# Masks of the second attention written ahead by narrow matmuls, and two small steps moved from VectorE to GpSimd

### Which function is being tuned?

```python
def _rel_shift(x):
    B, H, S, L = x.shape
    x = jnp.pad(x, ((0, 0), (0, 0), (0, 0), (1, 0)))
    x = x.reshape(B, H, L + 1, S)
    return x[:, :, 1:S + 1, :]
...
term1 = jnp.einsum('bhqd,bhkd->bhqk', Q, K)
term2 = jnp.einsum('bhqd,kd->bhqk', Q, r)
term3 = jnp.einsum('hd,bhkd->bhk', u, K)[:, :, None, :]
term4 = jnp.einsum('hd,kd->hk', v, r)[None, :, None, :]
scores = (term1 + term3 + _rel_shift(term2 + term4)) / jnp.sqrt(jnp.asarray(dk, dtype=x.dtype))
attn = jax.nn.softmax(scores, axis=-1)
out = jnp.einsum('bhqk,bhkd->bqhd', attn, V).reshape(B, S, H * dv)
```

### What was edited?

The mask of a first-tile unit, and of a second-tile unit other than the first of its tile, is no longer four 128x128 matmuls inside the scores. A new function `hide_next`, called at the end of each step right after the narrow matmuls with the values, writes the next unit's mask into its score banks by narrow matmuls (32 rows of the result each, up to 33 columns of every head): eight for a first-tile unit (two banks), four for a second-tile unit. They open the accumulation; the score matmuls add to it. For a first-tile unit `hide_next` waits for the last exponential of the unit two before, for a second-tile unit for the pick of the unit before. The first unit of a second tile keeps the wide masks. The argument `esm[..., 0]` and the denominators' sum `esm[..., 2]` are computed on GpSimd instead of VectorE; VectorE keeps the reciprocal.

```diff
--- before.py
+++ after.py
@@ -707,9 +707,7 @@
 
                                 pe.wait_ge(s_exp.sem, s_exp.spare(u * HG + (a + 1), 2 * HG))
                             if qt == 0:
-                                nc.tensor.matmul(main[:, a], qup[0:STK + 1, par, h, q], kst[0:STK + 1, par, h],
-                                                 start=(a % 2 == 0), stop=False, skip_group_check=True)
-                                ins = nc.tensor.matmul(main[:, a, 0:P], cb[:, 0], cb[:, 1],
+                                ins = nc.tensor.matmul(main[:, a], qup[0:STK + 1, par, h, q], kst[0:STK + 1, par, h],
                                                        start=False, stop=True, skip_group_check=True)
                             else:
                                 ins = nc.tensor.matmul(main[:, a], qlo[0:STK, par, h, q], kst[0:STK, par, h],
@@ -729,10 +727,12 @@
                                 ins = nc.tensor.matmul(other, qlo[0:STK, par, h, q], kst[0:STK, par, h, q],
                                                        start=(a == 0), stop=True, skip_group_check=True)
                             else:
-                                nc.tensor.matmul(other, qup[0:STK + 1, par, h, q], kst[0:STK + 1, par, h, q],
-                                                 start=(a == 0), stop=False, skip_group_check=True)
-                                ins = nc.tensor.matmul(other, cb[:, 0], cb[:, 1], start=False, stop=True,
-                                                       skip_group_check=True)
+                                last = tile_out is None
+                                ins = nc.tensor.matmul(other, qup[0:STK + 1, par, h, q], kst[0:STK + 1, par, h, q],
+                                                       start=(a == 0 and not last), stop=last, skip_group_check=True)
+                                if not last:
+                                    ins = nc.tensor.matmul(other, cb[:, 0], cb[:, 1], start=False, stop=True,
+                                                           skip_group_check=True)
                         return ins
 
                     if tile_out is None:
@@ -742,6 +742,29 @@
                         all_keys()
                         ins = other_side()
                     ins.then_inc(s_scores.sem, 1)
+
+                def hide_next(i, k, turns):
+
+                    u = i * BODY + k
+                    k = k % BODY
+                    qt = (k // HG) % QT
+                    if qt == 1 and turns:
+                        return
+                    if qt == 0:
+                        pe.wait_ge(s_exp.sem, s_exp.spare(u * HG + HG - 1, 2 * HG))
+                        places = [PS[:, 2 * (k % 2) + b].rearrange("p (a j) -> p a j", a=2) for b in range(2)]
+                    else:
+                        pe.wait_ge(s_pick.sem, s_pick.spare(u, 1))
+                        places = [PS[:, 4].rearrange("p (a j) -> p a j", a=HG)]
+                    for place in places:
+                        heads = place.shape[1]
+                        for g in range(P // VW):
+                            rows = slice(VW * g, VW * (g + 1))
+                            cols = slice(VW * g, min(VW * (g + 1) + 1, P))
+                            wide = cols.stop - cols.start
+                            nc.tensor.matmul(place[rows, :, cols], cb[:, 0, rows],
+                                             cb[:, 1, cols].rearrange("p (a j) -> p a j", a=1).to_broadcast([P, heads, wide]),
+                                             start=True, stop=False, tile_position=(0, VW * g), skip_group_check=True)
 
                 def turn(u, k):
                     k = k % BODY
@@ -802,7 +825,11 @@
                         turn(u - 2, k - 2)
                     if free_run or 3 <= u_min < UNITS + 3:
                         weigh(i, k - 3) if k - 3 < BODY else weigh(i + 1, k - 3 - BODY)
-
+                    if free_run or u_min + 1 < UNITS:
+                        hide_next(*((i, k + 1) if k + 1 < BODY else (i + 1, k + 1 - BODY)),
+                                  (k + 1) % HG == 0 and (free_run or u_min + 1 >= 8))
+
+                hide_next(0, 0, False)
                 for k in range(5):
                     step(0, k, k)
                 with pe.Fori(0, UNITS // BODY - 1) as i:
@@ -1206,12 +1233,8 @@
 
                     par = (k % BODY // HG) % 2
                     tile = i * (BODY // HG) + k % BODY // HG
-                    dve.wait_ge(s_otc.sem, s_otc.item(tile))
-                    dve.wait_ge(t_exp.sem, t_exp.item(tile))
-                    e_next, den, rden = esm[:, par, 1], esm[:, par, 2], esm[:, par, 3]
-                    nc.vector.tensor_tensor(den, otok[:, par, :, 8], e_next, ALU.add).then_inc(t_den.sem, 1)
                     dve.wait_ge(t_den.sem, t_den.item(tile))
-                    nc.vector.reciprocal(rden, den).then_inc(t_rden.sem, 1)
+                    nc.vector.reciprocal(esm[:, par, 3], esm[:, par, 2]).then_inc(t_rden.sem, 1)
 
                 def output_rows(i, k):
 
@@ -1222,16 +1245,6 @@
                                           PS[:, 4].rearrange("p (h w) -> p h w", w=VW)[:, :, 0:DH + 1])\
                                               .then_inc(s_otc.sem, 1)
 
-                def tile_arg(i, k):
-
-                    kk = k % BODY
-                    par = (kk // HG) % 2
-                    tile = i * (BODY // HG) + kk // HG
-                    dve.wait_ge(s_nmax.sem, s_nmax.item(i * BODY + kk))
-                    dve.wait_ge(t_on.sem, t_on.spare(tile, 2))
-                    nc.vector.tensor_tensor(esm[:, par, 0], nmax[:, par], nsd_now[:, par], ALU.subtract)\
-                        .then_inc(t_arg.sem, 1)
-
                 LAG = 5
 
                 def outputs(i, k):
@@ -1247,9 +1260,6 @@
                         pick_and_max(i, k, rows)
                     elif rows:
                         output_rows(i, k)
-                    if u_min is None or u_min < UNITS:
-                        if k % HG == HG - 1:
-                            tile_arg(i, k) if k < BODY else tile_arg(i + 1, k - BODY)
                     if u_min is None or 3 <= u_min < UNITS + 3:
                         outputs(i, k - 3)
                     done = k - LAG
@@ -1553,6 +1563,13 @@
                     nc.gpsimd.tensor_copy(nsd_now[:, par], nsd[:, bass.ds(tile, 1)].rearrange("p a h -> p (a h)"))\
                         .then_inc(t_nsd.sem, 1)
 
+                def tile_arg(tile, par):
+
+                    pool.wait_ge(s_nmax.sem, s_nmax.item(tile * HG + HG - 1))
+                    take_in(pool)
+                    nc.gpsimd.tensor_tensor(esm[:, par, 0], nmax[:, par], nsd_now[:, par], ALU.subtract)\
+                        .then_inc(t_arg.sem, 1)
+
                 def finish_tile(tile, par):
 
                     one = bass.ds(tile, 1)
@@ -1564,6 +1581,7 @@
                                             e_next.rearrange("p (h a) -> p h a", a=1).to_broadcast([P, H, DH]),
                                             ALU.mult).then_inc(t_v.sem, 1)
                     pool.wait_ge(s_otc.sem, s_otc.item(tile))
+                    nc.gpsimd.tensor_tensor(esm[:, par, 2], otok[:, par, :, 8], e_next, ALU.add).then_inc(t_den.sem, 1)
                     pool.wait_ge(t_v.sem, t_v.item(tile))
                     nc.gpsimd.tensor_tensor(now, now, otok[:, par, :, 0:DH], ALU.add).then_inc(t_sum.sem, 1)
 
@@ -1586,8 +1604,8 @@
                 tiles = BODY // HG
                 with pool.Fori(0, UNITS // BODY - 1) as i:
                     for j in range(tiles):
+                        tile_arg(i * tiles + j, j % 2)
                         pool.wait_ge(t_arg.sem, t_arg.item(i * tiles + j))
-                        take_in(pool)
                         next_scores(i * tiles + (j + 2), j % 2)
                         finish_tile(i * tiles + j, j % 2)
                         if j % QT == QT - 1:
@@ -1597,6 +1615,7 @@
                             take_in(pool)
                             pad_values(i * 2 + (2 + par), par)
                 for tile in range(NT - tiles, NT):
+                    tile_arg(tile, tile % 2)
                     if tile + 2 < NT:
                         pool.wait_ge(t_arg.sem, t_arg.item(tile))
                         next_scores(tile + 2, tile % 2)
```

### What did one profiled run look like?

The page is one execution under the profiler, slowest core; times in us unless marked ns, Lnnn a source line. Parts: engine busy times, 40 slices in busy tenths (PEclk is TensorE's granted clock), DMA queues, the critical chain, the costliest instruction groups (busy, mean ns, idle before and its releaser), DMA issues.

```text
span 649.6 us, 13502 instructions
## 1 busy us (share of the span) xinstructions
PE 548.9 (84%) x4042; PEld 363.6 (56%) x4043; DVE 407.6 (63%) x1022; ACT 341.0 (52%) x734; POOL 180.7 (28%) x232
## 2 busy tenths in 40 slices
PE   2988568979999968364859999999997797999997
PEld 2322163545666545254748878778875354566654
DVE  4799774623333274995749999999995472333323
ACT  6311076223333355753648999999996622233331
POOL 0377600451222303763002121211111035133220
PEclk9999877999999996786789999999999799899999
DMA  8950000022111080249893754685200001211104
GB/s 296 343 99 0 1 1 1 26 57 35 35 36 30 10 159 9 105 154 209 232 137 68 116 81 79 90 120 82 41 3 1 1 21 60 36 34 32 35 10 131
DMA packets 79846, 48.95 MB, mean 75 GB/s; under 512 B 10980, under 2 KB 76066, under 8 KB 79804
## 3 DMA queue, kind: packets, MB, share of 16 engines
q1 hardware_dynamic: 77312, 44.26, 32.4%
q0 software_dynamic: 2496, 4.22, 1.9%
HBM read 32.17 MB, written 17.20 MB: 76 GB/s over the span
## 4 chain that ended last, share of the span: by engine, by line
PE 55%; DVE 17%; issue 8%; ACT 8%; SPq 6%; DMA 4%; POOL 1%; DVEq 0%; ACTq 0%; POOLq 0%
PE PS L610 8%; PE PS L753 7%; PE PS L590 6%; PE PS L595 6%; SPq L292 6%; PE PS L770 4%; PE PS L518 4%; PE PS L602 3%; ACT xn L1296 3%; PE PS L525 3%; DVE PS L899 3%; DVE arena L908 2%; PE PS L710 2%; PE PS L530 2%; DVE stats L853 1%
## 5 line engine op out<-in xcount | busy, mean ns | idle before, releaser
L1422 ACT ACTIVATE arena<-PS,nmax 128x256 f32<-128x256 f32 x256 | 101.3, 488 | 17.1 <-DVE nmax L1200 15.7
L1497 POOL DMA_INDIRECT token_out<-arena,slot_ids x46 | 45.2, 983 | 129.4 <-DVE arena L1055 129.4
L1196 DVE TENSOR_REDUCE mxs<-PS 128x4 f32<-128x1024 f32 x64 | 78.4, 1224 | 2.2
L1429 ACT COPY arena<-PS 128x512 f32<-128x512 f32 x128 | 70.8, 625 | 9.1 <-PE PS L753 9.1
L753 PE MATMUL PS<-C,arena 128*128 128x128 f32 x512 | 70.3, 281 | 1.1 <-ACT arena L1429 0.9
L1356 ACT COPY arena<-PS 128x512 f32<-128x512 f32 x46 | 27.0, 586 | 79.4 <-PE PS L602 79.4
L610 PEld LDWEIGHTS PS<-w3t,arena 128*128 128x128 f32 x368 | 44.5, 191 | 34.4 <-issue 34.4
L1055 DVE COPY arena<-PS 128x128 f32 (+1 forms) x46 | 13.4, 292 | 79.8 <-PE PS L610 79.8
L753 PEld LDWEIGHTS PS<-C,arena 128*128 128x128 f32 x512 | 56.5, 143 | 5.8 <-ACT arena L1422 1.0
L1193 DVE COPY_PREDICATED PS<-msk,PS 128x512 f32<-128x512 uint8 x64 | 44.1, 690 | 19.5 <-PE PS L729 8.9
L610 PE MATMUL PS<-w3t,arena 128*128 x368 | 52.6, 286 | 3.2 <-ACT arena L1356 3.2
(11 more groups left out here) (155 smaller groups left out, 1057.8 us busy)
## 6 DMA issues: line engine op xcount, KB each, us to landing
arena<-query_parts SPq DMA_DIRECT2D x32, 192.0 KB
query_parts<-arena SPq DMA_DIRECT2D x12, 384.0 KB, 3.9
w<-w_dram SPq DMA_DIRECT2D x2, 2048.0 KB, 14.3
arena<-query_parts SPq DMA_DIRECT2D x32, 128.0 KB
arena<-key_parts SPq DMA_DIRECT2D x8, 384.0 KB
slot_rows<-crow SPq DMA_DIRECT2D x2, 1483.5 KB, 12.1
arena<-slot_rows SPq DMA_DIRECT2D x46, 64.5 KB, 1.9
w3t<-w_dram SPq DMA_DIRECT2D x8, 256.0 KB, 6.4
```

The source lines that it names most:

```text
L1196: nc.vector.tensor_reduce(mxs[:, k % 2], main, AX_X, ALU.max).then_inc(s_max.sem, 1)
L1422: nc.scalar.activation(pr[:, k % 2, a], main[:, a], ACT.Exp, scale=SCALE, bias=nmax[:, (k // HG) % 2, h:h + 1]).then_inc(s_exp.sem, 1)
L1429: nc.scalar.copy(prT[:, k % 2, 2 * a:2 * a + 2].rearrange("p a t -> p (a t)"), PS[:, 5 + a])\
L1497: pool.indirect_dma_start(token_out[:, :], bass.IndirectOffsetOnAxis(ap=slot_ids[:, s:s + 1], axis=0), er[:, s], None, bounds_check=TOK - ...
```

### What were the times without the change?

| what | value |
|---|---|
| time, median of 3 (lowest to highest) | 651.05 us (650.88 to 651.58) |
| profiled execution: time, span | 651.45 us, 649.6 us |
| busy share of the span: PE, PEld, DVE, ACT, POOL | 84%, 56%, 63%, 52%, 28% |
| busy in the 20 us from 440 to 460 (inside the loop): PE, DVE, ACT, POOL | 20.00, 18.96, 19.64, 4.10 us |
| granted TensorE clock in that stretch | 1.00 |

### What happened to the run time?

Run time stayed within half a per cent, up by 0.34%.

The changed kernel takes 653.30 us (median), beside 650.91 us for the kernel before in the same comparison: a ratio of 1.0034, with a 95% interval from 1.0018 to 1.0051, or about 2.2 us (1.2 to 3.3) slower. The profiled execution took 654.03 us with a span of 652.2 us.

A forecast was written before the change was run, and what follows sets the result against it. The prediction took TensorE's chain of waits to bound the second attention's loop, with VectorE full too. Second tiles' -2.5 us and first tiles' +3.6 us sum to +1.1 us, near 652.2 us, within 645.5 to 657.5.

The forecast's parts named there:

- a stall of 0.55 us: First-tile key: TensorE, through with narrow matmuls at 453.59, waits for exponentials of the key two before, ending at 454.14.
- The size of the loss inside first tiles: First tiles of the second attention's loop: 0.45 us lost a tile after VectorE's relief, +3.6 us over eight tiles.
- the start of the scores after the stall: First-tile key: 0.20 us of masks and a 0.2 us gap follow the stall, so scores start about 0.8 us later.
- The place of the loss: First-tile keys: each mask ahead of the scores waits; a pair of keys takes perhaps 0.2 us more after VectorE's relief.
- a gain of 2.5 us in second tiles: Second-tile keys gain about 0.14 us each, some 0.3 us a tile with VectorE's relief; -2.5 us over eight tiles.
- VectorE's relief: Second attention's loop: the 0.44 us argument and 0.17 us denominators' sum go to GpSimd, 0.6 us a tile off VectorE.
- The rival named ahead: Whole loop: stall only moves TensorE's phase, all 16 tiles gain 0.3 us, 646 us; no own chance, faster 0.38.

### Why was the prediction right in the time and wrong in three of its terms?

The forecast was 652.2 us, 1.1 us slower, with 645.5 to 657.5 us as the range; measured were 653.30 us beside 650.91 us, slower by a ratio of 1.0034 (1.0018 to 1.0051), or about 2.2 us. Direction and cause came as forecast. The change was twice as large, and three terms of the sum missed.

**The cause, as forecast.** A first-tile unit's mask is now written ahead of its scores, into the banks from which the unit two before is still being read, so TensorE, which works through its queue in order, stops for that unit's last exponential right after the narrow matmuls with the values. This wait is the main cause of the slowdown, and shown: with the wide masks back in first tiles the kernel took 650.59 us, 0.9992 of before (0.9977 to 1.0006), and with nothing but the wait added to that, 655.85 us, 1.0059 (1.0034 to 1.0084), 4.4 us more. In the trace TensorE's weight loads stood 21 times and 8.8 us in 120 us for the exponentials, and not once before. The forecast read it from two rows of before, narrow matmuls through at 453.59 and exponentials at 454.14: a stall of 0.55 us. The trace after shows 0.60 us in a unit that corresponds, and 0.42 us on average.

**The size of the loss inside first tiles.** The forecast put 0.45 us on each of eight first tiles, +3.6 us. Over ten tiles in the middle of the loop, five of each kind, a first tile went from 10.60 to 10.78 us on average, 0.18 us. One term was too big: for the start of the scores after the stall the forecast took 0.20 us for eight narrow masks and then a gap of 0.2 us. The eight masks went out at 454.23 and the next matmuls at 454.41, 0.18 us for masks and gap together. So in that unit the scores started 0.77 us after the last weight load of the narrow matmuls with the values, where it had been 0.19 us: 0.58 us later, and not about 0.8 us.

**The place of the loss.** The forecast spread the wait over the units of a first tile. It missed that the wait for the first unit of a first tile stands at the end of the second tile ahead of it, before the transposes of the outputs. Across that boundary a unit went from 3.11 to 3.62 us, and a second tile from 10.68 to 11.09 us on average. With only that unit's masks wide again, the kernel took 651.36 us, 0.9993 of before (0.9974 to 1.0011), the second tiles were back at 10.68 us, and ten tiles became 2.08 us shorter, of the 3.27 us by which the narrow first-tile masks had made them longer.

**The step that failed: a gain of 2.5 us in second tiles.** The forecast counted 0.14 us for each of three units of a second tile, and put these and VectorE's relief together at 0.3 us a tile. That is less than three times 0.14 us, and no reason is given. Even so, hardly anything of it came through. VectorE's relief alone (argument and denominators' sum on GpSimd, all masks wide) left 649.22 us, 0.9978 (0.9957 to 1.0000), with ten tiles only 0.18 us shorter, although VectorE lost 5.5 us of work in 120 us. With it, VectorE waits for TensorE ahead of 20 of 40 picks, where it was 5 before. With the narrow masks of the second tiles added (650.59 us), ten tiles lost another 0.14 us only. The forecast held that TensorE and VectorE had to gain together, and gave the third engine no term: ScalarE was busy 19.64 of 20 us before, more than VectorE with 18.96 us. In a second tile TensorE now runs ahead of ScalarE and is stopped: 0.70 us of waiting for ScalarE's copy of the transposed weights in one unit, while ScalarE works without a gap. That ScalarE then sets the pace is read from the trace; no run made its work less.

**The rival named ahead.** The rival was that the stall would only shift TensorE's phase and that all 16 tiles would gain from VectorE's relief (646 us). Both halves failed: the wait alone made ten tiles 3.76 us longer, and the relief alone made them 0.18 us shorter. That a later start of the scores comes round through the pick, the maxima and the exponentials, for which the unit two further on waits, fits this and is argued from the order of the program.

**What the other suspects weighed.** GpSimd's later argument is not the cause, by the 649.22 us with its steps alone. That the narrow matmuls themselves cost more than the wide ones is not the cause either: the wait without them in first tiles brought the whole loss. Writing them as well seems to give a little back, 109.35 us for ten tiles beside 109.84 us, but the intervals of the two times (653.30 and 655.85 us) overlap.

**How much was luck.** Errors cancelled in part: a first tile was to lose 0.45 us and lost 0.18 us; a second tile was to gain 0.3 us and lost 0.41 us, nearly all of it at the boundary. A pair of tiles was to lose 0.15 us and lost 0.59 us. Eight such pairs would be 4.7 us, by estimate, but in the profiled executions the loop lost time in the ten middle tiles alone (2.95 us): ahead of them it was 0.43 us shorter, after them as long as before. So a sum of 1.1 us lay closer to the measured 2.2 us than its terms deserved, and the range, 12 us wide, held a gain as well as a loss. The direction rested on the stall, which was real, and the forecast gave a slower kernel a chance of 0.44 only.

### What carries over to other kernels?

Work moved ahead in an in-order queue takes its waits along: before moving it, put the end of what it must wait for (here 454.14 us) beside the time at which the engine would reach it (453.59 us), and look at what stands behind it in the queue that does not need it. Where three engines are nearly full (here 99%, 94% and 95% of 120 us), do not count the relief of one, or of two, as time before the trace shows which wait ends last: taking 5.5 us of VectorE's 112.5 us of work away shortened ten tiles by 0.18 of 106.4 us. A moved wait is tried cheaply by adding only the wait.

### What did the runs show of the hardware?

In the kernel before, the argument's subtraction on VectorE, 128x16 with two inputs, took 0.17 us the first time, with GpSimd idle, and 0.44 us as a rule (median of 16), when it ran beside a GpSimd addition of 0.43 us that had started 0.02 us earlier and ended at nearly the same time:

```profile
320.89 0.17 DVE L1232 TENSOR_TENSOR esm<-nmax,nsd_now 128x16 f32<-128x16 f32 x1
...
468.14 0.43 POOL L1568 TENSOR_TENSOR arena<-arena 128x128 f32<-128x128 f32 x1 [5.41 <-DVE arena L1221]
468.16 0.44 DVE L1232 TENSOR_TENSOR esm<-nmax,nsd_now 128x16 f32<-128x16 f32 x1
```

Where it started 0.11 us after the addition (at 331.06 us) it took 0.35 us, and again ended with it. So some 0.27 us of the 0.44 us that the forecast counted as work was waiting, by the difference to the first time. The Trainium skill, in "SBUF — State Buffer", section "SBUF: two separate sides", says that a VectorE operation with two SBUF inputs and a GpSimd operation that reads SBUF exclude each other on a shared pair of ports for the whole instruction; these rows agree.

Going over from 128-column matmuls to the narrow ones of 32 columns left a gap ahead of the weight loads, 0.17 us each time from 365 to 485 us. Going back left 0.20 us after the narrow matmuls with the values, but 0.16 us as a rule after the four masks of a second-tile unit and only 0.05 us after the eight masks inside a first tile. Between the narrow matmuls with the values and the narrow masks after them there was none where nothing was waited for. The Trainium skill, in "TensorEngine Tiling (Array Packing)", section "Key Properties", says that a change of the tiling mode drains TensorE; gaps at the changes and none between agree with it, though their size differs with what went ahead.
